# Moving the first layer norm's statistics of later tiles from VectorE to ScalarE

### Which function is being tuned?

```python
def _layernorm(x, axis=-1, eps=1e-05):
    m = jnp.mean(x, axis=axis, keepdims=True)
    v = jnp.var(x, axis=axis, keepdims=True)
    return (x - m) / jnp.sqrt(v + eps)

h = jnp.maximum(_layernorm(x, axis=-1), 0.0)
x = x + _L0_gnn_ref(h, adj, adj, ...)   # scores, two softmaxes, fusion, W3 and W4
h = jnp.maximum(_layernorm(x, axis=-1), 0.0)
x = x + _L1_gnn_ref(h, adj, adj, ...)   # neighbour sums by adj and its transpose, Wadj, Wrev, Wself
return x
```

### What was edited?

For the turns from the third on (those whose first layer norm is made two turns ahead, 14 of the 16) the statistics of the first layer norm are made otherwise. Before, DVE took `bn_stats` of the four tiles, four `bn_aggr`, and one small operation that adds epsilon and scales. After, ACT makes two passes over each of the four tiles, both with `accum_out`: one Copy that sums x (`sum_x`), and one Square of x minus its mean (`sum_squares`); each also writes a float16 tile that nothing reads. DVE is left with three small operations: `mean0` (sum to minus mean), `variance0` (sum of squares to scaled variance) and `shift0`. The first two turns' statistics stay as they were. In ACT's order the four sums stand ahead of `norm1(t, 0)`, the squares of tiles 0 and 1 behind `norm1` of tiles 0 and 1, and the squares of tiles 2 and 3 behind `copy_tT(n, 2)`, ahead of the three `copy_agg`. In DVE's order `mean0` stands behind `norm1_shift(t, 0)`, and `variance0` behind `split_h2(t, 3)`, ahead of the three `split_agg`.

```diff
@@ -175,6 +175,10 @@
         rstd = sb("rstd", [P, 2, TILES])
         nmr = sb("nmr", [P, 2, TILES])
         spacer = sb("spacer", [P, 1])
+        xsum = sb("xsum", [P, TILES])
+        nmean = sb("nmean", [P, TILES])
+        xssq = sb("xssq", [P, TILES])
+        unused = sb("unused", [P, TILES, D], F16)
 
         adj_n = sb("adj_n", [P, 2, TILES, 2, N], I32)
         adj_l = sb("adj_l", [P, TILES, 2 * P], I32)
@@ -268,6 +272,9 @@
         s_exp = sem("s_exp")
         s_zexp = sem("s_zexp")
         s_h = sem("s_h")
+        s_xsum = sem("s_xsum")
+        s_xssq = sem("s_xssq")
+        v_nmean = sem("v_nmean")
         s_h_hi = sem("s_h_hi")
         h_placed = [sem("h_placed0"), sem("h_placed1")]
         h2_placed = [sem("h2_placed0"), sem("h2_placed1")]
@@ -530,6 +537,18 @@
                     nc.scalar.activation(h[:, i], xin[:, t.par, i], ACT.Relu, bias=nmr[:, 0, i:i + 1],
                                          scale=rstd[:, 0, i:i + 1]).then_inc(s_h, 1)
 
+            def sum_x(t):
+
+                act.wait_ge(x_in[t.par], t.dma(1, 1))
+                for i in range(TILES):
+                    nc.scalar.activation(unused[:, i], xin[:, t.par, i], ACT.Copy, accum_out=xsum[:, i:i + 1]).then_inc(s_xsum, 1)
+
+            def sum_squares(t, i):
+
+                act.wait_ge(v_nmean, t.count(1, -1))
+                nc.scalar.activation(unused[:, i], xin[:, t.par, i], ACT.Square, bias=nmean[:, i:i + 1],
+                                     accum_out=xssq[:, i:i + 1]).then_inc(s_xssq, 1)
+
             def high_h(t):
 
                 act.wait_ge(s_h, t.count(4, 4))
@@ -611,14 +630,23 @@
                 if more:
                     cast_adj(n)
                     copy_tT(n, 0)
+                if more2:
+                    sum_x(t.plus(2))
                 norm1(t, 0)
+                if more2:
+                    sum_squares(t.plus(2), 0)
                 norm1(t, 1)
+                if more2:
+                    sum_squares(t.plus(2), 1)
                 norm1(t, 2)
                 if more:
                     copy_tT(n, 1)
                 norm1(t, 3)
                 if more:
                     copy_tT(n, 2)
+                if more2:
+                    sum_squares(t.plus(2), 2)
+                    sum_squares(t.plus(2), 3)
 
                 def copy_agg(k):
                     act.wait_ge(agg_full, t.count(6, k + 1))
@@ -702,6 +730,23 @@
                 nc.vector.scalar_tensor_tensor(out=nmr[:, 0], in0=mv[:, 0, :, 0], scalar=-1.0, in1=rstd[:, 0],
                                                op0=ALU.mult, op1=ALU.mult).then_inc(v_nmr0, 1)
 
+            def mean0(t):
+
+                dve.wait_ge(s_xsum, t.count(4, -4))
+                nc.vector.tensor_scalar(nmean[:], xsum[:], -1.0 / D, None, ALU.mult).then_inc(v_nmean, 1)
+
+            def variance0(t):
+
+                dve.wait_ge(s_xssq, t.count(4, -4))
+                wait(dve, g_rstd0, t.count(1, 0))
+                nc.vector.tensor_scalar(ve[:, 0], xssq[:], H_SCALE ** -2 / D, EPS * H_SCALE ** -2, ALU.mult,
+                                        ALU.add).then_inc(v_ve0, 1)
+
+            def shift0(t):
+                dve.wait_ge(g_rstd0, t.count(1, 1))
+                wait(dve, s_h, t.count(4, 0))
+                nc.vector.tensor_tensor(nmr[:, 0], nmean[:], rstd[:, 0], ALU.mult).then_inc(v_nmr0, 1)
+
             def split_hT(t, c):
                 dve.wait_ge(s_hT_hi, t.count(3, c + 1))
                 nc.vector.tensor_tensor(hTp[:, :, 1, c], ps(J_HT + c).rearrange("p (t w) -> p t w", t=TILES),
@@ -868,6 +913,8 @@
                     masks(n)
                 residual0(t, 0)
                 norm1_shift(t, 0)
+                if more2:
+                    mean0(m)
                 residual0(t, 1)
                 split_h2(t, 0)
                 norm1_shift(t, 1)
@@ -879,13 +926,13 @@
                 residual0(t, 3)
                 split_h2(t, 2)
                 norm1_shift(t, 3)
+                split_h2(t, 3)
                 if more2:
-                    norm0_stats(m)
-                split_h2(t, 3)
+                    variance0(m)
                 for k in range(C):
                     split_agg(t, k)
                 if more2:
-                    norm0_shift(m)
+                    shift0(m)
                 if more:
                     shift_scores(n)
                 for k in range(C, 2 * C):
```

### What did one profiled run look like?

How to read it: one execution, slowest core, us unless ns; L and a number is a source line. 1 busy time by engine, 2 the same in 40 slices (tenths; PEclk the granted TensorE clock), 3 DMA queues, 4 the chain that set the end, 5 groups by cost and what they waited for, 6 DMA issues and landing times.

```text
span 813.7 us, 15860 instructions
## 1 busy us (share of the span) xinstructions
PE 740.2 (91%) x5669; PEld 467.9 (58%) x5669; DVE 662.4 (81%) x1498; ACT 359.1 (44%) x590; POOL 264.9 (33%) x273
## 2 busy tenths in 40 slices
PE   6849898989989898998989899998989999898978
PEld 4434565656556565655656565665656566565645
DVE  5688978888797888889797888979788897977754
ACT  4353536343453635345363534436363443635230
POOL 1332515143351505225160523525051342504010
PEclk8959999999999999999999999999999999999989
DMA  9524463635445373544537354443735354443131
GB/s 335 136 52 114 91 173 78 163 84 133 109 95 157 77 181 74 125 119 90 145 77 192 76 121 114 98 134 77 193 77 130 102 112 121 86 107 78 41 77 40
DMA packets 157083, 93.29 MB, mean 115 GB/s; under 512 B 102208, under 2 KB 151680, under 8 KB 157056
## 3 DMA queue, kind: packets, MB, share of 16 engines
q1 hardware_dynamic: 157056, 92.93, 47.0%
HBM read 30.77 MB, written 12.58 MB: 53 GB/s over the span
## 4 chain that ended last, share of the span: by engine, by line
issue 57%; POOL 25%; PE 10%; DVE 5%; ACT 1%; DMA 1%; POOLq 0%; SPq 0%; DVEq 0%
POOL x L473 9%; PE bank L1048 7%; POOL hn L465 6%; POOL hT L484 5%; POOL rstd L455 5%; PE bank L1121 1%; PE bank L1240 1%; DVE x L744 1%; DVE yz_lo L857 1%; DVE st L747 1%; DVE st L689 0%; DVE nmr L757 0%; DMA x<-in_w 0%; ACT hn L540 0%; ACT yz_hi L625 0%
## 5 line engine op out<-in xcount | busy, mean ns | idle before, releaser
L455 POOL TENSOR_TENSOR rstd<-ve,minus_half 128x1 f32<-128x1 f32 (+1 forms) x80 | 66.7, 834 | 472.9 <-DVE ve L752 417.5
L569 ACT ACTIVATE h2n<-x,nmr,rstd 128x384 f16<-128x384 f32 x64 | 45.2, 707 | 175.9 <-DVE nmr L757 175.9
L1121 PE MATMUL bank<-WselfT_hi,h2Tp 128*128 128x384 f16 x384 | 101.9, 327 | 0.0
L1048 PE MATMUL bank<-hTp,G_hi 128*128 128x512 f16 x288 | 87.7, 387 | 1.9 <-DMA hTp<-hn 1.9
L473 POOL TENSOR_TENSOR x<-xin,bias 128x384 f32<-128x384 f32 x64 | 82.9, 1323 | 5.4 <-DVE bias L1007 5.4
L1048 PE MATMUL bank<-WadjT_hi,yz_hi 128*128 128x384 f16 x192 | 63.3, 330 | 19.3 <-DVE yz_lo L857 19.3
L757 DVE SCALAR_TENSOR_TENSOR nmr<-mv,rstd 128x1 f32<-128x1 f32 x64 | 53.4, 835 | 29.1 <-POOL rstd L455 29.1
L465 POOL TENSOR_TENSOR hn<-h,hn 128x384 f16<-128x384 f32 x64 | 59.1, 955 | 41.4 <-ACT hn L540 41.4
L857 DVE SCALAR_TENSOR_TENSOR yz_lo<-bank,yz_hi 128x512 f16<-128x512 f32 x96 | 60.3, 684 | 14.8 <-ACT yz_hi L625 14.8
L849 DVE SCALAR_TENSOR_TENSOR yz_lo<-bank,yz_hi 128x512 f16<-128x512 f32 x96 | 58.9, 683 | 9.6 <-ACT yz_hi L609 9.6
L1048 PE MATMUL bank<-WadjT_hi,yz_lo 128*128 128x384 f16 x192 | 63.2, 329 | 0.0
(11 more groups left out here) (164 smaller groups left out, 1731.7 us busy)
## 6 DMA issues: line engine op xcount, KB each, us to landing
xin<-in_x SPq DMA_DIRECT2D x16, 768.0 KB, 4.6
h_parts<-hn SPq DMA_DIRECT2D x64, 192.0 KB, 3.5
h_parts<-h2n SPq DMA_DIRECT2D x128, 96.0 KB, 2.3
out<-x SPq DMA_DIRECT2D x64, 192.0 KB, 2.6
adj_l<-in_adj_lay SPq DMA_DIRECT2D x32, 256.0 KB, 3.9
adj_n<-in_adj_nat SPq DMA_DIRECT2D x16, 256.0 KB, 3.9
w1s<-in_w SPq DMA_DIRECT2D x3, 576.0 KB, 12.8
x<-in_w SPq DMA_DIRECT2D x3, 384.0 KB, 5.4
```

The costliest lines, as they stand in the source:

```text
L455: nc.gpsimd.tensor_tensor(rstd[:, ln, part], ve[:, ln, part], minus_half[:, part], ALU.pow).then_inc(signal, 1)
L569: nc.scalar.activation(h2n[:, i, 0], x1[:, t.par, i], ACT.Relu, bias=nmr[:, 1, i:i + 1], scale=rstd[:, 1, i:i + 1]).then_inc(s_h2_hi, 1)
L1048: last = nc.tensor.matmul(to, lhsT, rhs, start=(k == 0), stop=(k == len(products) - 1))
L1121: last = nc.tensor.matmul(ps(J_SELF[i], D), lhsT, rhs, start=False, stop=(k == len(g) - 1))
```

### How fast was the old version?

| | |
|---|---|
| Median of three runs | 814.9 us |
| The profiled execution's own time; its span | 815.7 us; 813.7 us |
| PE busy | 740.2 us (91%) |
| DVE busy | 662.4 us (81%) |
| ACT busy | 359.1 us (44%) |
| POOL busy | 264.9 us (33%) |
| Mean granted clock of TensorE | 0.979 of full |

### Did it help?

The edit cost 6.0% of the run time.

The kernel after took 863.93 us, the median of four runs (861.84 to 865.75), against 815.0 us for the kernel before beside it (814.69 to 816.35). The ratio is 1.0596, with a 95% interval of 1.0569 to 1.0623: 49 us slower, where 830 us had been forecast, with a range that ended at 840.

What follows compares the result with a forecast made beforehand. PE, busy 91%, was taken to wait for DVE's neighbour splits, 19.3 us in 16 waits. Squares, mean's operation and accumulation added 1.1 to 1.3 us a turn, 15 to 18 us over 14 turns: 830 us, range 821 to 840.

Steps and rivals of the forecast that it cites:

- the sum: Whole loss per turn, from the squares' delay, mean's operation and accumulation price: 1.1 to 1.3 us, 15 to 18 over 14 turns.
- The term for the squares: Ahead of ACT's copies, squares of tiles 2 and 3 cost 1.25 us, so DVE's splits start 0.96 us later.
- The price of the accumulated sum: On ACT's new passes, the accumulation's unknown price was estimated at 0.1 us a pass.
- The mean's small operation: On DVE between the second norm's shift and the next residual, it adds about 0.1 us a turn.
- The size of what VectorE gives back: Taking the statistics off DVE alone would bring at most 0.36 us a turn, 5 us over 14 turns.
- a way in which the time might end on the other side: If DVE's load gated PE and the two squares slipped into ACT's opened time: 810 us; chance of faster 0.08.
- the four sums and the first two squares: On ACT, these passes fit into idle time as it waits for DVE ahead of each second norm.
- the later root on GpSimd and first norm on ScalarE: The later reciprocal root on POOL and first norm on ACT go into waits that they have now.

### Why was the prediction wrong?

The prediction gave 830 us, with a range that ended at 840; the kernel took 863.9, against 815.0 before. The prediction said that the kernel would be slower, and why: ScalarE's squares of tiles 2 and 3 stand right ahead of the copies of the neighbour sums, so that VectorE's splits and TensorE come later. That mechanism is in the trace. The two squares took 1.20 us, TensorE's wait grew from 1.12 to 1.98 us in the turns looked at and from 19.3 to 30.8 us over the run, and, with VectorE's loop at its old place, moving just these two squares to earlier places brought the kernel from 828.4 to 810.0 us. But this mechanism makes only some 13 of the 49 us.

**The step that failed is the sum, which held only work on the engines.** It took "1.1 to 1.3 us a turn, 15 to 18 us over 14 turns" for the whole loss, and had no term for where the change leaves VectorE's code. The main cause of the 49 us is another: the place of VectorE's code. The two turns ahead of the loop lost 16 of VectorE's instructions, and the loop, moved by them, no longer had its code at hand when it jumped back. At each of five jumps VectorE stood still for some 4 us behind its first operation, 19.6 us in all, on "issue", and for some 1.8 us ahead of it. TensorE waited 21.4 us for the first splits, against 0.4 us before. Behind each of the five gaps its granted clock fell to 0.50 or 0.51 in a window of 2 us, and its busy time was 754.7 us, against 742.4 us in a kernel with the whole change and sixteen memsets ahead of the loop, that put the loop back to its old place. The wait and the busy time, 21.0 and 12.3 us, make 33.3 us beside a difference of 31.8 us between the spans of the two (860.0 and 828.2). The two profiled executions are the fastest of the one kernel and the slowest of the other; by the medians, each taken against the kernel before that ran beside it, the code's place costs 36 us of the 49.

That it is the place and not the work was shown from both sides. With the change whole and sixteen memsets at the head of VectorE's program the kernel took 828.4 us, with four 828.0 us, with one 868.9 us. With the change in the two turns ahead of the loop alone, and the loop's work as it was, it took 848.4 us. Between 260 and 660 us the instruction queue moved 17 packets of some 8 KB (0.14 MB by 17) in the kernel after and none in the kernel before or in that with sixteen memsets.

The Trainium skill, page "Runtime: NRT & Kernel Launch", section "Instruction fetch mechanics", says that most engines hold 512 instructions, refilled in blocks of 256, and that a taken branch to a place outside the two blocks held waits for a fetch. The traces agree in what they can show: the kernel before and those with four and with sixteen memsets loaded no code between 260 and 660 us, the kernel after loaded 17 packets there, and its VectorE stopped at each jump back. By the page's blocks that would be a loop that lies in two of them, and one that reaches a few instructions into a third. That the edge is one of a block of 256 is the page's statement; the runs show an edge between one and four instructions from the place of the loop in the kernel after.

The Trainium skill, page "TensorE: Matmul & The Clock Gate", section "What's actually happening", says that the throttled state is the default and that activity releases it. The trace agrees: the clock was 0.50 behind the gap of 4.14 us, and back at 1.00 in the window from 473 us, while TensorE worked on.

**The term for the squares was too large.** 15 to 18 us were forecast; with the code's effect taken away the kernel took 828.4 us, 12.7 us over the one before. TensorE's wait grew by 0.86 us a turn where 0.96 had been reckoned for the squares alone: they took 1.20 us in place of 1.25, and the splits then started 0.61 us behind the first copy in place of 0.66. The price of the accumulated sum, estimated at 0.1 us a pass, did not show: its read takes 0.19 us, but the next pass starts 0.09 us into it, and the 1.20 us lie under the 1.25 that had been reckoned without any such price. The mean's small operation cost 0.07 us a turn where 0.1 was said (start at 476.87 us, the next operation at 476.94).

**The size of what VectorE gives back was right a turn, and luck in the total.** At most 0.36 us a turn was the reckoning for the statistics taken away alone, and 810 us the time if the squares found idle time on ScalarE. With the squares moved into such time the wait fell by 0.33 us in the turn looked at, from 19.3 to 14.1 us over the run, and the kernel took 810.0 us. That this meets 810 to the tenth is luck: the reckoning leaves out the mean's small operation, and against the 815.7 us of the kernel before beside it the gain was 5.7 us and not 5. The prediction gave this as a way in which the time might end on the other side; it needed another order of ScalarE's program than the change has.

**What was right besides:** the four sums and the first two squares fit into ScalarE's waits, and the later root on GpSimd and first norm on ScalarE did not delay TensorE in a way that shows: with the loop's code at its old place none of TensorE's other waits grew by more than 1 us over the run.

### What carries over to other kernels?

In a kernel with a loop, an edit ahead of the loop can cost tens of microseconds by where it leaves the loop's code; here an edit of the two turns ahead of the loop cost 33. Look for a wait on "issue" just behind the jump back and for packets of an instruction queue inside the loop. A part of such a stop can be booked on another engine, as the 1.8 us a jump were here; compare the start of the waiting operation with the end of what it waits for. Before an edit is judged, move the loop by a few idle instructions and time it again.

Work moved to an engine with idle time must also stand in that idle time: with two of the eight passes ahead of the copies the kernel was 1.5% slower, with these two some operations earlier 0.8% faster.

### What did the runs show of the hardware that was not expected?

Where VectorE's loop reached a few instructions too far, it stopped at each of the five jumps back. In the kernel after the stop lay on both sides of its first operation: some 1.8 us more than usual ahead of it and 3.8 to 4.1 us behind it. When one small instruction was put ahead of the loop, the whole stop lay ahead of it, 6.7 to 7.0 us with the half microsecond that VectorE mostly waits there anyway. With four put there it did not stop at all.

A gap of 4.14 us on TensorE costs more than itself: the granted clock behind it was 0.50 and then 0.78 in two windows of 2 us. In two of the long turns of the kernel after it fell a second time, behind the wait for the neighbour splits: in one of them some 24 us on, to 0.50 between 390 and 392 us, behind waits of 0.68, 0.71 and 1.98 us, and in the other to 0.50 between 596 and 598 us. These turns took 55.4 us; of the three long turns without it two took 53.3 us, and the first in the loop 54.8. It fell so in one turn without a stop too (0.50 between 336 and 338 us, the turn of 49.7 us), and once in the kernel with sixteen memsets (618 to 620 us), but at no such wait in the loop of the kernel before, nor in that with the change in the two leading turns alone. In the undisturbed turn at 412.75 us waits of 0.92, 0.78 and 1.98 us left it at 1.00. Why they differ stays open. By the lengths of the turns such a fall costs some 2 us. The kernel after has three of them against one with sixteen memsets, and this may be most of what lies between the 36 us and the 31 us that the code's place cost with and without the new work in the loop; no run tests that.

`accum_out` on ScalarE showed next to no price at 128x384. Each read of a sum takes 0.19 us, but the next pass starts 0.09 us into it: Square passes with it follow each other at 0.60 us (435.29 and 435.89), against 2.50 us for four Relu passes without it (which write float32 where the Square writes float16, so they are near to it and not like it), and Copy passes at 0.51 us (466.94 and 467.44).
